# Cross attention of a decoder kernel: scores as 32-row tiles of the array, passes of 4 heads by 512 queries

## The chip, the core and the metric

The kernel runs on one core of a Trainium2 chip. Its time is the device time of one launch in microseconds. TensorE (PE; PEld are its weight loads) multiplies, ScalarE (ACT) applies functions such as the exponential, VectorE (DVE) does elementwise work and GpSimd (POOL) does nearly nothing in the stage that is changed. PSUM, into which PE writes, has eight banks of 512 columns in fp32. A launch took 2955.82 us in the median of 3 runs (2952.52 to 2956.04).

## What is computed

The program is a two-layer decoder over 1024 positions of width 128: linear attention, cross attention, a mixture of experts, an LSTM, a second attention over the same context and a second mixture. Only the cross attention is changed. It has 1024 queries, 6404 context rows and 16 heads of 8 numbers:

```python
q = q.reshape(B, Lq, H, hd).transpose(0, 2, 1, 3)
...
scores = jnp.einsum('bhqd,bhkd->bhqk', q, k) * SCALE
scores = jnp.where(context_mask[:, None, None, :], scores, -jnp.inf)
attn = jax.nn.softmax(scores, axis=-1)
out = jnp.einsum('bhqk,bhkd->bhqd', attn, v)
```

## The kernel before

`cross_attention` first writes the keys to SBUF (`key_rows`), the values (`values`) and the scaled queries, then calls `attend`, which is the part that is changed, and then projects the result. The 6404 context rows make NK = 51 tiles of 128 keys. The 16 heads make NG = 4 groups of G0 = 4. In `key_rows` and `query_rows` each head of a group has 32 partitions: its 8 numbers stand there several times, in high and low parts of fp32, beside two rows that subtract a bound from the score, one for the mask, and zeros. So a score of one head is a product over 32 partitions, and the four heads of a group lie at partitions 0, 32, 64 and 96. A value row has 9 numbers for a head: 8 values and a one, which gives the softmax's denominator.

The loop of `attend` runs over the group g and over NI = 17 iterations i of U0 = 3 key tiles. For each key tile and head:

1. DVE multiplies the key tile of all four heads by a mask (`stage_keys`, L860), so that `key_tile` holds for each head 128 rows with only its own 32 nonzero, and copies the 9 value columns into tiles of 32 (`stage_values`, L864).
2. PE multiplies (`scores`, L693): 128 rows by 128 keys by 1024 queries, in fp32r, as two matmuls of 512 columns into two banks. Three pairs of banks take turns (banks 0 to 5), so the scores of step c wait until the exponentials of step c - 3 are done.
3. ACT takes the exponential of both banks at once (L784), 128 x 1024, into one of twelve SBUF tiles.
4. PE weighs (`weigh`, L703): for a key tile and one half of the queries, four matmuls in fp32, one for each head, with 32 columns of weights each and so each into its own 32 partitions of bank 6 or 7. An fp32 matmul shows as two instructions in the trace.

PE's order is written by hand in `body`: four matmuls of scores (two steps), then four of weigh (one half of a key tile), and so on, with the scores 7 steps ahead. Loops on PE, ACT and DVE are hardware loops (`Fori`). At each of the four group ends `zeros` (L710) closes and opens banks 6 and 7 with matmuls of zeros and DVE copies the sums away (`keep_sums`, L877) while PE waits. After the last group ACT straightens the sums (L797), PE transposes them (L773), and DVE divides by the denominators (L899, L901).

Two branches for scores over a safe bound (`with pe.If(bits > SAFE_BITS)`) are not run with these inputs.

Of the kernel before, what the change touches and what calls it, by code (L numbers as in the profile page):

```python
# [16 lines left out]
F32 = mybir.dt.float32  # L17
F32R = mybir.dt.float32r
# [6 lines left out]
P = 128  # L25
# [610 lines left out]
def attend(nc, kept, ps, a, scaled, guard, attended, flag):  # L636

    key_rows, values, ident = kept["key_rows"], kept["values"], kept["ident"]
    NP = U0 * G0
    BODY = U0 * G0
    SG = NK * G0
    AHEAD = 7
    with ExitStack() as own:
# [7 lines left out]
        packed = exps[NP - 1].rearrange("p (t h r) -> p t h r", h=G0, r=ROW).bitcast(F32R)  # L656

        sums = [values[:, 0:T // ROW, g * G0:(g + 1) * G0, 0:D0] for g in range(NG)]
        inverse = m.sb("inverse", [P, NT, G0])
# [4 lines left out]
        s_key, s_value, s_score, s_exp, s_weighted, s_open = (m.sem(n) for n in ("key_tile", "value_tile", "scores", "exps", "weighted", "opened"))  # L664
        s_closed, s_sums, s_straight, s_back, s_inv, s_norm = (m.sem(n) for n in ("closed", "sums", "sums_straight", "sums_turned", "inverse", "normalised"))
# [11 lines left out]
        with nc.Block() as block:  # L677
# [6 lines left out]
            def _(pe):  # L684
                def scores(g, i, c):
# [11 lines left out]
                def weigh(g, i, n, b):  # L697

                    if b == 0:
                        pe.wait_ge(s_value, g * NK + i * U0 + (n + 1))  # L700
                        pe.wait_ge(s_exp, g * SG + i * BODY + G0 * (n + 1))
# [4 lines left out]
                    if b:  # L706
                        last.then_inc(s_weighted, 1)

                def zeros(b, opening):
                    return nc.tensor.matmul(ps[:, 6 + b, :], ident[:, :], zero[:, :].to_broadcast([P, HALF]), start=opening, stop=not opening,  # L710
                                            skip_group_check=True)

                def body(g, i, last_of_group=False, last=False):
                    for n in range(U0):
                        for b in range(2):
                            weigh(g, i, n, b)
                            if last_of_group and n == U0 - 1 and b:
# [1272 lines left out]
```

## Time and profile before

| | |
|---|---|
| median of 3 runs | 2955.82 us |
| profiled execution, first to last instruction | 2954.9 us |
| first score matmul to last weigh matmul of the loop | 207.1 to 1089.2 us |
| ACTIVATE L784, 816 in all | 1022 ns each |
| granted TensorE clock over the loop | 1.00 |

The profiled execution has one time, its span of 2954.9 us from the first to the last instruction; the median of the runs without a profile is 0.9 us longer. The page's strip of 40 slices shows the program's stages: the cross attention's loop fills slices 4 to 14 of PE and ACT, and the second attention most of slices 19 to 38. All sums below are made against the profiled execution. Busy PE means that a matmul was in its pipeline, and the matmuls overlap, so how long a stream of them takes is read from their starts.

### The profile page before, as it was taken

How to read it: one execution, taken by the hardware profiler on the slowest of the kernel's cores; microseconds unless marked ns; L12 is line 12 of the kernel's file. 1: busy time of each engine (PE TensorE's matmuls, PEld its weight loads, DVE VectorE, ACT ScalarE, POOL GpSimd, SP SyncE). 2: the span in 40 equal slices, each digit the busy share in tenths (PEclk: the TensorE clock that was granted, in tenths of full speed). 3: DMA queues.
4: the chain of work that ended last, by engine and by line, in shares of the span. 5: the costliest groups of instructions: out<-in, count | busy, mean ns of one | idle time of the engine just before them, and what ended most of it. 6: DMA issues, size and time to landing. Idle time of an engine off the chain costs nothing. (4 is left out here: it accounts for less than half of the span.)

```text
span 2954.9 us, 37112 instructions
## 1 busy us (share of the span) xinstructions
PE 2690.9 (91%) x12950; PEld 1790.0 (61%) x12950; DVE 1233.9 (42%) x1969; ACT 2058.4 (70%) x2140; POOL 104.4 (4%) x91
## 2 busy tenths in 40 slices
PE   5849999999999987549999999999999999999979
PEld 3733333333333336417877777777777777778858
DVE  4842222222222226464445445454454544544454
ACT  1539989989989972147777767678677786777831
POOL 0500000000000001100000000000000000000010
PEclk8769999999999997759999999999999999999979
DMA  1100000000000001200000000000000000000020
GB/s 31 35 3 0 0 0 0 0 0 0 0 0 0 0 2 48 54 2 1 1 4 1 1 4 1 4 0 1 4 1 4 0 1 4 1 2 0 1 61 8
DMA packets 37464, 20.83 MB, mean 7 GB/s; under 512 B 14128, under 2 KB 34352, under 8 KB 37232
## 3 DMA queue, kind: packets, MB, share of 16 engines
q1 hardware_dynamic: 37360, 19.31, 2.7%
q8 instruction: 81, 1.33, 0.2%
q14 instruction: 23, 0.19, 0.0%
HBM read 18.78 MB, written 0.52 MB: 7 GB/s over the span
## 5 line engine op out<-in xcount | busy, mean ns | idle before, releaser
L1884 DVE TENSOR_TENSOR hed_exps_low<-hed_exps,hed_exps_high 128x1024 fp32r<-128x1024 f32 x472 | 578.3, 1225 | 765.9 <-ACT hed_exps_high L1702 765.6
L784 ACT ACTIVATE loop_exps<-ps 128x1024 f32<-128x1024 f32 x748 | 728.9, 1022 | 87.3 <-PE ps L693 87.3
L1697 ACT ACTIVATE hed_exps<-ps,hed_minus 128x1024 f32<-128x1024 f32 x472 | 526.5, 1115 | 205.4 <-PE ps L1565 205.3
L1702 ACT ACTIVATE hed_exps_high<-ps,hed_minus 128x1024 fp32r<-128x1024 f32 x472 | 527.1, 1117 | 118.4 <-PE ps L1578 118.0
L693 PEld LDWEIGHTS ps<-loop_query_rows,loop_key_tile 128*128 128x128 f32 x1632 | 275.8, 188 | 376.4 <-ACT loop_exps L784 294.4
L693 PE MATMUL ps<-loop_query_rows,loop_key_tile 128*128 (+1 forms) x1632 | 490.0, 422 | 2.2 <-DVE loop_key_tile L860 2.2
L703 PE MATMUL ps<-loop_exps,loop_value_tile 128*32 128x512 f32 x2992 | 433.6, 604 | 0.2 <-ACT loop_exps L784 0.2
L1565 PE MATMUL ps<-hed_r_media_high,lat_z_cols_high 128*128 128x512 f32 x816 | 340.2, 417 | 39.8 <-ACT hed_exps_high L1702 25.5
L1578 PE MATMUL ps<-hed_exps_low,lat_z_rows_high 128*128 128x512 f32 x944 | 376.0, 398 | 0.0
L1578 PE MATMUL ps<-hed_exps_high,lat_z_rows_low 128*128 128x512 f32 x944 | 373.7, 396 | 0.0
L1578 PE MATMUL ps<-hed_exps_high,lat_z_rows_high 128*128 128x512 f32 x944 | 371.9, 394 | 1.1 <-DVE hed_exps_low L1884 1.1
L1565 PE MATMUL ps<-hed_r_media_low,lat_z_cols_high 128*128 128x512 f32 x816 | 328.4, 402 | 0.0
L1565 PE MATMUL ps<-hed_r_media_high,lat_z_cols_low 128*128 128x512 f32 x816 | 324.3, 397 | 0.0
L864 DVE TENSOR_SCALAR loop_value_tile<-ctx_values 128x36 f32 (+1 forms) x204 | 37.9, 186 | 641.7 <-PE ps L703 641.7
L1565 PEld LDWEIGHTS ps<-hed_r_media_high,lat_z_cols_high 128*128 128x128 f32 x816 | 155.4, 190 | 88.1 <-ACT hed_exps_high L1702 31.2
L1578 PEld LDWEIGHTS ps<-hed_exps_high,lat_z_rows_high 128*128 128x128 f32 x944 | 179.7, 190 | 47.2 <-DVE hed_exps_low L1884 1.5
L1578 PEld LDWEIGHTS ps<-hed_exps_low,lat_z_rows_high 128*128 128x128 f32 x944 | 178.7, 189 | 42.6
L1578 PEld LDWEIGHTS ps<-hed_exps_high,lat_z_rows_low 128*128 128x128 f32 x944 | 179.1, 190 | 39.8
L1565 PEld LDWEIGHTS ps<-hed_r_media_high,lat_z_cols_low 128*128 128x128 f32 x816 | 155.5, 191 | 38.2 <-issue 1.1
L1565 PEld LDWEIGHTS ps<-hed_r_media_low,lat_z_cols_high 128*128 128x128 f32 x816 | 156.1, 191 | 36.2 <-issue 5.0
L860 DVE TENSOR_TENSOR loop_key_tile<-ctx_key_rows,loop_head_rows 128x512 fp32r<-128x512 f32 x204 | 141.3, 693 | 43.3 <-PE ps L693 32.1
L703 PE MATMUL ps<-att_scaled,loop_value_tile 128*32 128x512 f32 x272 | 142.2, 605 | 0.0
(356 smaller groups left out, 2215.4 us busy)
## 6 DMA issues: line engine op xcount, KB each, us to landing
ctxb_rows<-in_ctx SPq DMA_DIRECT2D x16, 192.0 KB, 2.4
mixb_picks_in<-in_picks SPq DMA_DIRECT2D x1, 1024.0 KB, 6.1
mixb_picks_in<-in_picks SPq DMA_DIRECT2D x1, 704.0 KB, 4.3
mixb_w_gate<-in_L_ffn_exp_gate SPq DMA_DIRECT2D x1, 704.0 KB, 5.9
mixb_w_up<-in_L_ffn_exp_up SPq DMA_DIRECT2D x1, 704.0 KB, 7.5
mix_w_down<-in_L_ffn_exp_down SPq DMA_DIRECT2D x1, 704.0 KB, 6.6
x<-in_x SPq DMA_DIRECT2D x1, 512.0 KB, 4.2
lat_w_q<-in_L_xattn_Wq SPq DMA_DIRECT2D x8, 64.0 KB, 2.2
```

The lines of the kernel that those rows point to most:

```text
L693: last = nc.tensor.matmul(ps[:, 2 * (c % 3) + b, :], key_tile[c // G0 % U0][:, c % G0, :], query_rows[:, g, b * HALF:(b + 1) * HALF], star ...
L703: last = nc.tensor.matmul(ps[h * ROW:(h + 1) * ROW, 6 + b, :], value_tile[n][:, h, :], exps[n * G0 + h][:, b * HALF:(b + 1) * HALF], start ...
L784: nc.scalar.activation(exps[c], ps[:, 2 * (c % 3):2 * (c % 3) + 2, :].rearrange("p b c -> p (b c)"), ACT.Exp).then_inc(s_exp, 1)
L860: nc.vector.tensor_tensor(key_tile[n][:, :, :], key_rows[:, g, bass.ds(i * CHUNK + n * P, P)].bitcast(F32).unsqueeze(1).to_broadcast([P, G ...
L864: nc.vector.tensor_scalar(value_tile[n][:, :, 0:D0 + 1], values[:, i * U0 + n, bass.ds(g * G0, G0), :], 1.0, None, ALU.mult).then_inc(s_va ...
L1565: last = nc.tensor.matmul(ps[:, 2 * (t % 2) + c, :], z_cols[zp][:, t * P:(t + 1) * P], group[rp][:, c * HALF:(c + 1) * HALF], start=n == 0 ...
L1578: last = nc.tensor.matmul(ps[:, (4 if t < NM else 6) + c, :], z_rows[zp][:, t, :], e[t % 2][:, c * HALF:(c + 1) * HALF], start=t == first ...
L1697: nc.scalar.activation(exps[t % 2][:, :], pair, ACT.Exp, bias=minus[:, 0:1]).then_inc(s_exp, 1)
L1702: nc.scalar.activation(high[t % 2][:, :], pair, ACT.Exp, bias=minus[:, 0:1]).then_inc(s_high, 1)
L1884: nc.vector.tensor_tensor(low[t % 2][:, :], exps[t % 2][:, :], high[t % 2][:, :].bitcast(F32), ALU.subtract).then_inc(s_low, 1)
```

## The change

The work is cut differently. A pass is now one group of four heads by 512 queries, so there are 8 passes instead of 4 groups. Inside a pass the 51 x 4 products of a key tile with a head stand in one row, and three consecutive ones make a unit u; there are 544 units. The scores of a unit are three matmuls, each with the 32 rows of its own head in both operands, read in place from `key_rows` and `query_rows` (the tiles staged by DVE are gone), into three banks. Two sets of three banks take turns, so unit u waits for the exponentials of unit u - 2. One ACTIVATE takes the exponential of the set, 128 x 1536. The value operand is read in place too, 9 columns wide. A key tile is weighed as soon as the unit that holds its last head has its exponentials; three of four units are followed by such a weighing. The sums of a pass are opened with one matmul of zeros, in the bank that the pass before does not use, two key tiles before that pass ends, and turned while the next pass is running. All loops are unrolled.

```diff
-    NP = U0 * G0
-    BODY = U0 * G0
-    SG = NK * G0
-    AHEAD = 7
+    WIDE = 3
+    UNITS = NK * G0 // WIDE
+    RING = 6
+    NPASS = 2 * NG
+    NU, NTILES = NPASS * UNITS, NPASS * NK
+
+    def slot(c):
+
+        return c // (NK * G0), c // G0 % NK, c % G0
...
-        key_tile = [m.sb(f"key_tile{n}", [P, G0, P], F32R) for n in range(U0)]
-        value_tile = [m.sb(f"value_tile{n}", [P, G0, ROW]) for n in range(U0)]
-
-        exps = [scaled[:, :, :].rearrange("p t c -> p (t c)")] + [m.sb(f"exps{n}", [P, T])[:, :] for n in range(1, NP)]
...
+        exps = m.sb("exps", [P, RING, WIDE, HALF])
+        sums = [m.sb(f"sums{n}", [P, HALF]) for n in range(2)]
...
-                    if not (isinstance(g, int) and g == 0 and isinstance(i, int) and i == 0 and c < 3):
-                        pe.wait_ge(s_exp, g * SG + i * BODY + (c - 2))
-                    if c % G0 == 0:
-                        pe.wait_ge(s_key, g * NK + i * U0 + (c // G0 + 1))
-                    for b in range(2):
-                        last = nc.tensor.matmul(ps[:, 2 * (c % 3) + b, :], key_tile[c // G0 % U0][:, c % G0, :],
-                                                query_rows[:, g, b * HALF:(b + 1) * HALF], start=True, stop=True)
+                def scores(u):
+
+                    if u >= 2:
+                        pe.wait_ge(s_exp, u - 1)
+                    for n in range(WIDE):
+                        p, t, h = slot(WIDE * u + n)
+                        g, b = divmod(p, 2)
+                        rows = slice(h * ROW, (h + 1) * ROW)
+                        last = nc.tensor.matmul(ps[:, WIDE * (u % 2) + n, :], key_rows[rows, g, t * P:(t + 1) * P],
+                                                query_rows[rows, g, b * HALF:(b + 1) * HALF], start=True, stop=True)
                     last.then_inc(s_score, 1)
...
+                def weigh(tile):
+                    p, t = divmod(tile, NK)
+                    g = p // 2
                     for h in range(G0):
-                        last = nc.tensor.matmul(ps[h * ROW:(h + 1) * ROW, 6 + b, :], value_tile[n][:, h, :],
-                                                exps[n * G0 + h][:, b * HALF:(b + 1) * HALF], start=False, stop=False,
+                        c = tile * G0 + h
+                        last = nc.tensor.matmul(ps[h * ROW:h * ROW + D0 + 1, 6 + p % 2, :], values[:, t, g * G0 + h, :],
+                                                exps[:, c // WIDE % RING, c % WIDE, :], start=False, stop=t == NK - 1,
                                                 skip_group_check=True)
...
+                def open_sums(p):
+
+                    if p >= 2:
+                        pe.wait_ge(s_norm, p - 1)
+                    nc.tensor.matmul(ps[:, 6 + p % 2, :], ident[:, :], zero[:, :].to_broadcast([P, HALF]), start=True, stop=False,
+                                     skip_group_check=True)
+
+                def turn_sums(p):
+                    pe.wait_ge(s_sums, p + 1)
+                    for t in range(NT // 2):
+                        last = nc.tensor.transpose(ps[:, 6 + p % 2, t * P:(t + 1) * P], sums[p % 2][:, t * P:(t + 1) * P], ident[:, :])
+                    last.then_inc(s_back, 1)
...
+                pe.wait_ge(s_queries, NG)
+                open_sums(0)
+                for u in range(NU + 2):
+                    if u < NU:
+                        scores(u)
+                    else:
+                        pe.wait_ge(s_exp, u - 1)
+                    for tile in range(NTILES):
+
+                        if (tile * G0 + G0 - 1) // WIDE == u - 2:
+                            p, t = divmod(tile, NK)
+                            if t == 3 and p:
+                                turn_sums(p - 1)
+                            if t == NK - 2 and p + 1 < NPASS:
+                                open_sums(p + 1)
+                            weigh(tile)
+                turn_sums(NPASS - 1)
...
-                        nc.scalar.activation(exps[c], ps[:, 2 * (c % 3):2 * (c % 3) + 2, :].rearrange("p b c -> p (b c)"),
-                                             ACT.Exp).then_inc(s_exp, 1)
...
+                for u in range(NU):
+                    act.wait_ge(s_score, u + 1)
+                    if u >= RING:
+
+                        act.wait_ge(s_weighted, (WIDE * (u - RING) + WIDE - 1) // G0 + 1)
+                    nc.scalar.activation(exps[:, u % RING, :, :], ps[:, WIDE * (u % 2):WIDE * (u % 2) + WIDE, :], ACT.Exp).then_inc(s_exp, 1)
...
+                for p in range(NPASS):
+                    g, b = divmod(p, 2)
+                    dve.wait_ge(s_weighted, (p + 1) * NK)
+                    nc.vector.tensor_copy(sums[p % 2][:, :], ps[:, 6 + p % 2, :]).then_inc(s_sums, 1)
+                    dve.wait_ge(s_back, p + 1)
+                    back = ps[:, 6 + p % 2, :].rearrange("p (t h r) -> p t h r", h=G0, r=ROW)
+                    if p:
+                        dve.wait_ge(s_norm, p)
                     nc.vector.reciprocal(inverse[:, :, :], back[:, :, :, D0]).then_inc(s_inv, 1)
...
```

PE in the middle of the loop, before: rows of one iteration. `loop_exps` and `att_scaled` both hold exponentials, `loop_key_tile` and `loop_value_tile` the staged operands; a row of 32x512 is one head's weigh.

```order
L693 MATMUL ps<-loop_query_rows,loop_key_tile 128x512 [waits loop_exps]
L693 MATMUL ps<-loop_query_rows,loop_key_tile 128x512
L689 ISA
L691 ISA [waits loop_exps]
L693 MATMUL ps<-loop_query_rows,loop_key_tile 128x512 [waits loop_key_tile]
L693 MATMUL ps<-loop_query_rows,loop_key_tile 128x512
L703 MATMUL ps<-loop_exps,loop_value_tile 32x512 x4
```

PE in the middle of a pass, now: the stretch over four units (a repeating pattern of three key tiles).

```order
L702 MATMUL ps<-loop_exps,ctx_values 9x512 x4
L693 MATMUL ps<-loop_query_rows,ctx_key_rows 128x512 [waits loop_exps]
L693 MATMUL ps<-loop_query_rows,ctx_key_rows 128x512 x2
L693 MATMUL ps<-loop_query_rows,ctx_key_rows 128x512 [waits loop_exps]
L693 MATMUL ps<-loop_query_rows,ctx_key_rows 128x512 x2
L702 MATMUL ps<-loop_exps,ctx_values 9x512 x4
L693 MATMUL ps<-loop_query_rows,ctx_key_rows 128x512 [waits loop_exps]
L693 MATMUL ps<-loop_query_rows,ctx_key_rows 128x512 x2
L702 MATMUL ps<-loop_exps,ctx_values 9x512 x4
L693 MATMUL ps<-loop_query_rows,ctx_key_rows 128x512 [waits loop_exps]
L693 MATMUL ps<-loop_query_rows,ctx_key_rows 128x512 x2
L702 MATMUL ps<-loop_exps,ctx_values 9x512 x4
```

Four score matmuls and four weigh matmuls in turn have become three and four, with one place in four units where two groups of three scores stand together; the waits for the staged tiles are gone.

ACT over the loop, before (a piece) and now (all of it).

```order
L784 ACTIVATE loop_exps<-ps 128x1024 [waits loop_weighted]
...
L784 ACTIVATE loop_exps<-ps 128x1024 [waits loop_scores]
```

```order
L767 ACTIVATE loop_exps<-ps 128x1536 [waits loop_scores] x6
L767 ACTIVATE loop_exps<-ps 128x1536 [waits loop_weighted,loop_scores] x538
```

The 816 activations of 1024 columns are now 544 of 1536, each with a wait for the scores and for the weighing that frees its place in the ring.

## Rows read from the trace of the kernel before

**Rows 1.** The page: engines, then the strip of 40 slices
```profile
PE 2690.9 (91%) x12950; PEld 1790.0 (61%) x12950; DVE 1233.9 (42%) x1969; ACT 2058.4 (70%) x2140; POOL 104.4 (4%) x91
PE   5849999999999987549999999999999999999979
ACT  1539989989989972147777767678677786777831
```
**Rows 2.** Groups by line, 207 to 1089 us: busy, mean | idle before, releaser
```profile
L784 ACT ACTIVATE loop_exps<-ps 128x1024 f32<-128x1024 f32 x748 | 728.9, 1022 | 87.3 <-PE ps L693 87.3
L693 PE MATMUL ps<-loop_query_rows,loop_key_tile 128*128 (+1 forms) x1632 | 490.0, 422 | 2.2 <-DVE loop_key_tile L860 2.2
L703 PE MATMUL ps<-loop_exps,loop_value_tile 128*32 128x512 f32 x2992 | 433.6, 604 | 0.2 <-ACT loop_exps L784 0.2
L710 PE MATMUL ps<-loop_zero,ident 128*128 128x512 f32 x28 | 13.8, 615 | 2.2 <-DVE ctx_values L877 2.2
```
**Rows 3.** Timeline of one period: start, length, engine, line, operation, count [idle before]
```profile
402.09 0.76 PEld L693 LDWEIGHTS ps<-loop_query_rows,loop_key_tile 128*128 128x128 f32 x4 [0.84 <-ACT loop_exps L784]
402.09 1.20 PE L693 MATMUL ps<-loop_query_rows,loop_key_tile 128*128 x4
402.85 1.94 ACT L784 ACTIVATE loop_exps<-ps 128x1024 f32<-128x1024 f32 x2 [0.18 <-PE ps L693]
403.21 0.16 PEld L703 LDWEIGHTS ps<-loop_exps,loop_value_tile 128*32 128x32 f32 x8 [0.37 <-issue]
403.21 1.07 PE L703 MATMUL ps<-loop_exps,loop_value_tile 128*32 128x512 f32 x8
404.21 0.19 PEld L693 LDWEIGHTS ps<-loop_query_rows,loop_key_tile 128*128 128x128 f32 x1 [0.84 <-ACT loop_exps L784]
```
**Rows 4.** The same period in narrow windows: single matmuls
```profile
402.43 0.63 PE L693 MATMUL ps<-loop_query_rows,loop_key_tile 128*128 x2
402.89 0.40 PE L693 MATMUL ps<-loop_query_rows,loop_key_tile 128*128 x1
403.21 0.64 PE L703 MATMUL ps<-loop_exps,loop_value_tile 128*32 128x512 f32 x4
403.67 0.61 PE L703 MATMUL ps<-loop_exps,loop_value_tile 128*32 128x512 f32 x4
```
**Rows 5.** Timeline, PE after the last group
```profile
1088.08 1.07 PE L703 MATMUL ps<-loop_exps,loop_value_tile 128*32 128x512 f32 x8
1089.08 1.99 PE L710 MATMUL ps<-loop_zero,ident 128*128 128x512 f32 x4
1090.91 3.85 PE L773 MATMUL ps<-ident,loop_exps 128*128 128x128 f32 x32
```
**Rows 6.** Groups by line and shape, ACT: activations of other widths
```profile
L401 ACT ACTIVATE ctx_key_rows<-ps 128x512 f32 x36 | 18.6, 587 | 0.0
L1040 ACT ACTIVATE mix_w_gate_high<-mixb_w_gate 128x2176 fp32r<-128x2176 f32 x1 | 2.0, 2009 | 0.0
L1040 ACT ACTIVATE mix_w_gate_high<-mixb_w_gate 128x1760 fp32r<-128x1760 f32 x1 | 1.7, 1670 | 0.0
```
**Rows 7.** Timeline, 204 to 212 us: the start of the loop
```profile
205.06 1.23 DVE L824 TENSOR_SCALAR loop_query_rows<-ps 128x1024 f32 x1 [2.17 <-PE ps L673]
207.06 5.04 PE L693 MATMUL ps<-loop_query_rows,loop_key_tile 128*128 128x512 f32 x12 [2.15 <-DVE loop_key_tile L860]
208.32 1.02 ACT L784 ACTIVATE att_scaled<-ps 128x1024 f32<-128x1024 f32 x1 [20.71 <-PE ps L693]
```
**Rows 8.** DVE at the stage's end, and a copy of 512 columns
```profile
1095.19 0.36 DVE L899 RECIPROCAL loop_inverse<-ps 128x32 f32<-128x32 f32 x1
1095.58 0.42 DVE L901 TENSOR_TENSOR att_scaled<-ps,loop_inverse 128x256 f32<-128x256 f32 x1
L631 DVE COPY prj_turned<-ps 128x512 f32<-128x512 f32 x1 | 0.7, 691 | 0.0
```
**Rows 9.** Stretches: length, busy PE, PEld, DVE, ACT, POOL, PEclk, DMA
```profile
209.00:1088.50 879.50, 877.10 (x4917) 343.46 (x4919) 180.77 (x414) 790.75 (x816) 0.00 (x0) 1.00 0.00 0
57.80:78.30 20.50, 11.70 (x33) 8.64 (x33) 9.57 (x16) 2.55 (x6) 5.40 (x8) 0.50 0.45 48
```

More of the change, by code:

```diff
@@ L705, in weigh @@
                                                 skip_group_check=True)
[L706 to L717, printed above, removed]
-                                for bank in range(2):
-                                    closed = zeros(bank, False)
-                                closed.then_inc(s_closed, 1)
-                            for step in range(n * G0 + AHEAD + 2 * b, n * G0 + AHEAD + 2 * b + 2):
-                                if step < BODY:
-                                    scores(g, i, step)
-                                elif not last_of_group:
-                                    scores(g, i + 1, step - BODY)
-                                elif not last:
-                                    scores(g + 1, 0, step - BODY)
@@ L729, in open_sums @@
-                def open_sums():
-                    for bank in range(2):
-                        opened = zeros(bank, True)
-                    opened.then_inc(s_open, 1)
-                def group(g, last=False):
-                    with pe.Fori(0, NI - 1) as i:
-                        body(g, i)
-                    body(g, NI - 1, last_of_group=True, last=last)
+                    last.then_inc(s_weighted, 1)
+                def open_sums(p):
[3 more added lines that the diff above has]
+                                     skip_group_check=True)
@@ L759, in _ @@
                         turn_queries(x_turned)
-                for c in range(AHEAD):
-                    scores(0, 0, c)
-                open_sums()
-                with pe.Fori(0, NG - 1) as g:
-                    group(g)
-                    pe.wait_ge(s_sums, g + 1)
-                    open_sums()
-                group(NG - 1, last=True)
-                for g in range(NG):
-                    pe.wait_ge(s_straight, g + 1)
-                    for t in range(NT):
-                        last = nc.tensor.transpose(ps[:, 2 * g + t // 4, (t % 4) * P:(t % 4 + 1) * P],
-                                                   exps[1 + g][:, t * P:(t + 1) * P], ident[:, :])
-                    last.then_inc(s_back, 1)
+                pe.wait_ge(s_queries, NG)
@@ L777, in _ @@
+                turn_sums(NPASS - 1)
             @block.scalar
             def _(act):
-                def body(g, i, first=False):
-                    for c in range(BODY):
-                        act.wait_ge(s_score, g * SG + i * BODY + (c + 1))
-                        if c % G0 == 0 and not first:
-                            act.wait_ge(s_weighted, g * NK + i * U0 + (c // G0 - 2))
-                        nc.scalar.activation(exps[c], ps[:, 2 * (c % 3):2 * (c % 3) + 2, :].rearrange("p b c -> p (b c)"),
-                                             ACT.Exp).then_inc(s_exp, 1)
@@ L787, in _ @@
-                body(0, 0, first=True)
-                with act.Fori(1, NI) as i:
-                    body(0, i)
-                with act.Fori(1, NG) as g:
-                    with act.Fori(0, NI) as i:
-                        body(g, i)
-                act.wait_ge(s_weighted, NG * NK)
-                for g in range(NG):
-                    act.wait_ge(s_sums, g + 1)
-                    nc.scalar.activation(exps[1 + g].rearrange("p (n h d) -> p n h d", h=G0, d=D0), sums[g], ACT.Copy).then_inc(s_straight, 1)
+                for u in range(NU):
[3 more added lines that the diff above has]
+                    nc.scalar.activation(exps[:, u % RING, :, :], ps[:, WIDE * (u % 2):WIDE * (u % 2) + WIDE, :], ACT.Exp).then_inc(s_exp, 1)
@@ L801, in _ @@
                 step = stepper(dve)
-                for tile in value_tile:
-                    step(nc.vector.memset(tile[:, :, :], 0.0), s_set, wait=False)
                 step(nc.vector.memset(zero[:, :], 0.0), s_set)
```

60 lines of the change are left out of this document (10 added, 50 removed).

## The prediction

> **What bounds the kernel now.** First the page's strip: where the cross attention's loop runs (slices 4 to 14) PE is at 9 in every slice and ACT at 8 or 9, so both are candidates and the strip alone can't tell [rows 1]. Then the groups of that stretch: ACT waited 87.3 us for the score matmuls, PE's matmuls practically for nobody (2.2 us) [rows 2]. So PE sets the pace and ACT is not far behind. The timeline of one period shows why. Scores begin at 402.09 and again at 404.21, so two score steps and half a weighing of a key tile's 1024 queries take 2.12 us, in which ACT has 1.94 us of work and waits 0.18 [rows 3]. The 0.84 us put down to ACT before PEld's first load is no bound: the PE row beside it has no idle time, it was weighing. There are 408 such periods: 865 us. The 16 matmuls of zeros add 14 us, each of two instructions: the last four instructions fill the time from 1089.08 to the transposes at 1090.91, which without a load of 0.11 is 0.43 us for one and 0.87 for a matmul [rows 5]. Together 879; the loop runs from 207.06 to 1088.08 + 1.07 = 1089.15, 882 us.
>
> **Pieces of a period.** From the starts of single matmuls [rows 4]: the first score matmul starts at 402.09, the second at 402.43, the fourth at 402.89. So a stream of 512 fp32r columns takes (402.89 - 402.43)/2 = 0.23 us, and the first one 0.34, of which 0.11 is its weight load. The fourth stream ends at 402.89 + 0.23 = 403.12 and the weigh load begins at 403.21 [rows 3]: 0.09 us to empty the array at a change of tiling. Scores of four: 0.11 + 4 x 0.23 + 0.09 = 1.12. The weighing takes the rest, 404.21 - 403.21 = 1.00, its own 0.09 included. In it four matmuls of about 0.6 us all lie inside 0.64 us, and the next four start 0.46 later; a single instruction of zeros over the whole array takes 0.43. So four 32-column tiles of the array do run at once and cost what one does. That is the nearest evidence for the question on which this change turns: no row shows 32-row tiles.
>
> **Scores as row tiles.** 1632 score matmuls stay 1632 [rows 2]; each now uses a quarter of the array's rows, and the three of a unit use different quarters and different banks. The unknown cost is bounded from both sides. Best, they overlap as the column tiles do: 0.11 + 0.23 + 2 x 0.01 + 0.09 = 0.45 us for a unit. Worst by the rows of today, one after another: 0.11 + 3 x 0.23 + 0.09 = 0.89. I take 0.45, as the column tiles are the nearest row. The Trainium skill (TensorE: Matmul & The Clock Gate, Part 3) gives 3.07 times the speed for four row tiles of 512 columns, where perfect overlap would give 4; by that, four streams of 0.23 would take 0.30, three no more, and a unit 0.50. No run here shows it yet.
>
> **Four units, three key tiles** (the pattern in which PE's rows now repeat). PE: three times 0.45 + 1.00, and one group of scores more that directly follows another, without a change of tiling and with its loads beside the streams before it, 0.25 to 0.45: at most 4.80 us. The same work took 3 x 2.12 = 6.36 before.
>
> **ACT.** 1022 ns for 1024 columns and 587 for 512 give 0.85 ns a column, and 2009 against 1670 for 2176 and 1760 columns 0.815 [rows 6]. Back to back a 1024 costs 1.94 - 1.02 = 0.92 start to start. A 1536 adds 512 x 0.833 = 0.427: 1.45 us long, 1.347 start to start (1.337 to 1.355 by either slope). Four take 5.39. So ACT becomes the bound, with PE at 4.8 of 5.39. Total 544 x 1.347 = 733 us. The reading of three banks instead of two has no row; a bank's border costs nothing that the slope from one bank to two shows. If the 1.5 wider one cost 1.5 times the 0.92 it would be 1.38, 751 in all, 18 us more, which the range covers.
>
> The Trainium skill (TensorEngine Tiling, PSUM Bottleneck) says the same of this case in general: tiling speeds up TensorE but not the reading of PSUM, which may become the limit. If it weren't so, PE's 136 x 4.80 = 653 us would count.
>
> **Two sets of banks instead of three.** Unit u may only start when exponential u - 2 is done. If ACT runs without a gap, exponential u - 2 ends 1.45 after its start and exponential u starts 2.69 after it. Between lie 0.05 for the semaphore, the scores (0.11 + 0.25 + 0.16 until the last result is in PSUM, the 0.16 from a matmul's 0.40 against its stream of 0.23) and 0.05: 0.62, and 2.07 < 2.69, so 0.62 us of slack. A unit with weighing takes PE 1.45 against ACT's 1.35, three in a row lose 0.30 of that slack, and the fourth gives it back. It holds, with 0.3 us to spare. What uses it up are the passes' edges: an opening (0.11 + 0.87 + 0.09 = 1.07 us) and four transposes (0.11 each [rows 5], with load and change 0.64), both queued on PE ahead of a weighing and the next scores. At seven of each, less the 0.3, ACT stands 7 x (0.77 + 0.34) = 8 us. The waits of the transposes for DVE's copy cost nothing: the copy (0.69 [rows 8]) starts at the pass's end, the transposes three key tiles later (5.4 us).
>
> **DVE's staging** (204 x 0.69 and 204 x 0.19 us) goes, and with it nothing of the path: it was hidden. The wait that goes at each group's end, PE for DVE's copies, is 2.2 us for all [rows 2]. The weigh matmuls with 9 columns instead of 32 stream the same 512 columns: nothing. The unrolled code has PE fetch more instructions; no row prices it, other unrolled stages show PE at 9 in the strip [rows 1], so I take nothing.
>
> **Start and end.** Queries are ready at 206.28 [rows 7]. Before, PE started at 207.06, after the first staged keys, and the first exponential at 208.32. Now a matmul of zeros comes first, at the lower clock, where everything takes double: 0.05 + 0.21 + 1.74 + 0.1, then scores of 0.9 with hops: first exponential at 209.3. It runs 733 + 8 + 0.1 to 950.4; the last weighing adds 1.1: 951.5. Then the copy 0.74, four transposes 0.76, reciprocal (a quarter of the queries of one now: at most 0.3) and product 0.35 with hops: 953.6. Before, the last product ended at 1095.58 + 0.42 = 1096.0 [rows 8]. Difference: 142.4 us, of which 138 lie in the loop (882 to 744, start included) and the rest is the shorter end (no straightening, 4 transposes instead of 32). From 2955.8 that gives **2813 us**.
>
> **Rivals.**
> *A, as above:* 2813; own range 2797 to 2832.
> *B, the matmuls overlap but the weight loads follow each other.* Each load is 128 columns, 0.11 us. For it: the four score loads fill 0.76 us [rows 3]. Against it: the four loads of the weighing take 0.16 us for eight [rows 3]. A unit then costs 0.45 + 0.21, with weighing 1.66; three of them and one of 0.5 to 0.7 are 5.6 us against ACT's 5.39: 136 x 5.6 = 762 and the edges 14: loop 776, that is 2847. The Trainium skill (TensorE: Matmul & The Clock Gate, LDWEIGHTS) says that a load's time goes by its columns, not its rows, so that a load of 32 rows by 128 columns takes the same as a full one; here that is 0.11 each, and it decides nothing unless they queue.
> *C, the row tiles run one after another.* Three times 0.89 + 1.00 and 0.69 are 6.36, exactly today's. ACT waits again. 865, the 8 zeros (7) and transposes (4): 876 instead of 882, the end saves 3: 2947. Two sets of banks don't hurt there, since PE is the limit.
> *D, slower: the granted clock falls in the loop.* It is 1.00 (2.4 GHz) over the whole loop today [rows 9] with PE's streams 1.79 of 2.12 us. Then they are (3 x 1.10 + 0.25)/5.39, two thirds, and a third of the rows and a quarter of the weigh's columns idle in them. For it: a stretch at 57.8 us with PE 57% busy has 0.50 [rows 9]. Against it: PE never pauses over 0.5 us. At the lower level (1.2 GHz) all of PE's 4.80 doubles: 136 x 9.6 = 1306 us of loop, 3370 in all. It would be slower than before as soon as a quarter of the loop ran so: 142 / (1306 - 744).
>
> **Chances.** A 0.69, B 0.14, C 0.09, D 0.08. What this kernel's measurement can tell from no change is 0.2%, 6 us. C's 2947 lies 9 us below today, so two parts in three of it count as the same: faster 0.69 + 0.14 + 0.03 = 0.86, same 0.06, slower 0.08. The range reaches from A's low end to beyond B, 2797 to 2868, and leaves out C and D.
>
> **What would show it.** A: ACTIVATE 1.45 us, starts 1.35 apart, nearly never waiting, 544 of them in 741 us; the three score matmuls of a unit start within 0.03 us of each other; PE waits for ACT in three units of four or in the fourth; PEclk 1.00. B: starts 0.1 apart, ACT idle some 40 us. C: starts 0.23 apart, ACT idle 140. D: PEclk under 1 between 211 and 950. The ACTIVATE longer than 1.5 us, or PE standing at its instruction queue, would make me wrong in another way.

## The result, and the profile after

The changed kernel takes 2803.87 us in the median of 4 runs (2802.05 to 2807.51) against 2954.24 before (the three runs above, whose median is 2955.82, and a fourth of 2952.67): 0.949 of it, with an interval of 0.9476 to 0.9503. It is 150 us faster; 142 were forecast. Repeated twice later, beside the kernel before, it took 0.9491 and 0.9483 of that one's time.

The page of the changed kernel, for the same lines as [rows 1] and [rows 2] (the engines, the strip of 40 slices, then groups: busy us, mean ns, idle before and its releaser):

```profile
PE 2456.8 (88%) x12934; PEld 1591.3 (57%) x12934; DVE 1055.9 (38%) x1558; ACT 1997.9 (71%) x1864; POOL 104.2 (4%) x91
PE   4748888888888693499999999999999999999979
ACT  1529999999999612477678677676786777768731
PEclk8859999999999896599999999999999999999979
L767 ACT ACTIVATE loop_exps<-ps 128x1536 f32<-128x1536 f32 x544 | 733.4, 1711 | 26.6 <-PE ps L693 26.5
L693 PE MATMUL ps<-loop_query_rows,ctx_key_rows 32*128 32x512 f32 x1632 | 274.9, 498 | 81.9 <-ACT loop_exps L767 79.8
L702 PE MATMUL ps<-loop_exps,ctx_values 128*9 128x512 f32 x3264 | 428.4, 597 | 0.3 <-ACT loop_exps L767 0.3
```

In the loop PE and ACT have changed places. ACT is at 9 in each of the loop's slices (4 to 13) and waits 26.6 us for PE, 21.5 of them before the first exponential; before the change it waited 87.3 plus 20.7 at the start. PE has fallen to 8 and now waits 80 us for ACT, where [rows 2] had 2.2 for all causes. The strip of the clock is at 9 in these slices.

The timeline of five microseconds in the middle of a pass, beside [rows 3]:

```profile
500.58 0.19 PEld L693 LDWEIGHTS ps<-loop_query_rows,ctx_key_rows 32*128 32x128 f32 x3 [0.86 <-ACT loop_exps L767]
500.58 0.50 PE L693 MATMUL ps<-loop_query_rows,ctx_key_rows 32*128 32x512 f32 x3
501.01 0.12 PEld L702 LDWEIGHTS ps<-loop_exps,ctx_values 128*9 128x9 f32 x8 [0.24 <-issue]
501.01 1.05 PE L702 MATMUL ps<-loop_exps,ctx_values 128*9 128x512 f32 x8
501.99 0.19 PEld L693 LDWEIGHTS ps<-loop_query_rows,ctx_key_rows 32*128 32x128 f32 x3 [0.86 <-ACT loop_exps L767]
...
503.40 0.50 PE L693 MATMUL ps<-loop_query_rows,ctx_key_rows 32*128 32x512 f32 x3
504.61 0.51 PE L693 MATMUL ps<-loop_query_rows,ctx_key_rows 32*128 32x512 f32 x3 [0.71 <-ACT loop_exps L767]
```

Three loads fill 0.19 us where four filled 0.76; three matmuls fill 0.50 where four filled 1.20. The row tiles run at once, three starts within 7 ns. A unit's scores with the change of tiling take 501.01 - 500.58 = 0.43 us, the weighing 501.99 - 501.01 = 0.98. In the unit without a weighing PE stands 0.71 us until an exponential is done: the bound is ACT.

**Where the 150 us come from.** Between the barriers around `attend` the stage took 910.0 us before (186.2 to 1096.2) and takes 764.8 now (184.1 to 948.9): 145.2. The rest of the 150 (6.7 us in this pair of traces) lies in stages that the change does not touch. Everything outside this stage took 2044.9 us in the trace before, 2038.2 in the one after, and between 2032.7 and 2048.1 in the eleven traces of the experiments, with no order in them, so a difference of this size between two traces can be chance. It isn't shown that all of it is: the medians put the gain at 150.4, 148.8 and 150.4 us in three comparisons, where the stage gains 145.2, 146.3 and 144.9, and of the kernel before there is only one trace.

### The profile page after: what moved, and what is told of

Same layout as the page of the kernel before. It is cut to its first block and busy times, and to the rows that moved or that the text cites. A ratio compares the mean times of both kernels' runs of the same rounds, so it can differ in the third digit from the quotient of the medians.

```text
span 2803.0 us, 33231 instructions
## 1 busy us (share of the span) xinstructions
PE 2456.8 (88%) x12934; PEld 1591.3 (57%) x12934; DVE 1055.9 (38%) x1558; ACT 1997.9 (71%) x1864; POOL 104.2 (4%) x91
## 5 line engine op out<-in xcount | busy, mean ns | idle before, releaser
L1817 DVE TENSOR_TENSOR hed_exps_low<-hed_exps,hed_exps_high 128x1024 fp32r<-128x1024 f32 x472 | 578.4, 1225 | 764.0 <-ACT hed_exps_high L1635 763.7
L767 ACT ACTIVATE loop_exps<-ps 128x1536 f32<-128x1536 f32 x544 | 733.4, 1711 | 26.6 <-PE ps L693 26.5
L702 PE MATMUL ps<-loop_exps,ctx_values 128*9 128x512 f32 x3264 | 428.4, 597 | 0.3 <-ACT loop_exps L767 0.3
L693 PEld LDWEIGHTS ps<-loop_query_rows,ctx_key_rows 32*128 32x128 f32 x1632 | 102.8, 182 | 476.4 <-ACT loop_exps L767 460.2
L693 PE MATMUL ps<-loop_query_rows,ctx_key_rows 32*128 32x512 f32 x1632 | 274.9, 498 | 81.9 <-ACT loop_exps L767 79.8
L1089 ACT ACTIVATE mixb_silu<-ps 128x1024 f32<-128x1024 f32 (+1 forms) x31 | 31.9, 1029 | 127.2 <-PE ps L1013 127.2
L702 PEld LDWEIGHTS ps<-loop_exps,ctx_values 128*9 128x9 f32 x3264 | 48.4, 88 | 105.0 <-issue 103.0
```

The source lines that it names most:

```text
L693: last = nc.tensor.matmul(ps[:, WIDE * (u % 2) + n, :], key_rows[rows, g, t * P:(t + 1) * P], query_rows[rows, g, b * HALF:(b + 1) * HALF] ...
L702: last = nc.tensor.matmul(ps[h * ROW:h * ROW + D0 + 1, 6 + p % 2, :], values[:, t, g * G0 + h, :], exps[:, c // WIDE % RING, c % WIDE, :], ...
L767: nc.scalar.activation(exps[:, u % RING, :, :], ps[:, WIDE * (u % 2):WIDE * (u % 2) + WIDE, :], ACT.Exp).then_inc(s_exp, 1)
L1089: nc.scalar.activation(silu[n % 2][0:k, :], bank[0:k, 0:T], ACT.Silu).then_inc(s_silu, 1)
L1817: nc.vector.tensor_tensor(low[t % 2][:, :], exps[t % 2][:, :], high[t % 2][:, :].bitcast(F32), ALU.subtract).then_inc(s_low, 1)
```

## Experiments

Nine kernels (e1 to e9) in three groups of runs, each beside the kernel before, two of them also beside the changed one (a2, a3). Each ratio is to the kernel before in the same group, whose medians were 2955.33 (a2, e5, e3, e4), 2953.06 (e1, e2, e6) and 2954.86 us (a3, e7, e9, e8). In the table the stage is the time between the two barriers, and a pass is the time of 68 exponentials (one eighth of the loop), both of the profiled execution. In all runs of e1 and e8 the granted clock was lower (0.83 to 0.91 as the mean of a run, against 0.94 to 0.95 in the others) and the times scatter widely, so for these two the median is given with its range and no ratio.

| kernel | us, median | ratio to before, interval | stage us | a pass us |
|---|---|---|---|---|
| before | 2954.24 | | 910.0 | |
| changed | 2803.87 | 0.949, 0.9476 to 0.9503 | 764.8 | 92.11 |
| a2, changed again | 2806.52 | 0.9491, 0.9473 to 0.9509 | 763.7 | 92.11 |
| e5, zeros gone from passes 2 to 7 | 2798.60 | 0.9475, 0.9455 to 0.9495 | 758.5 | 91.50 |
| e3, two banks in three sets | 2828.01 | 0.9580, 0.9560 to 0.9599 | 786.5 | 94.83 |
| e4, two thirds of the exponentials | 2687.43 | 0.9092, 0.9075 to 0.9110 | 646.2 | 77.44 |
| e1, one quarter of the rows for all | 3121.47 (3027.97 to 3212.61) | | 1081.7 | 191.6 to 108.8 |
| e2, whole array | 2940.22 | 0.9957, 0.9940 to 0.9974 | 894.2 | 108.6 |
| e6, before with row tiles alone | 2839.82 | 0.9614, 0.9593 to 0.9636 | 796.6 | |
| a3, changed again | 2804.47 | 0.9483, 0.9464 to 0.9501 | 765.1 | 92.11 |
| e7, no zeros | 2801.97 | 0.9482, 0.9464 to 0.9500 | 758.0 | 91.49 |
| e9, no zeros, transposes in the gap | 2799.11 | 0.9468, 0.9453 to 0.9484 | 757.7 | 91.35 |
| e8, e1 with the array warm first | 3218.79 (3033.81 to 3299.62) | | 1170.2 | 198.2 to 108.8 |

### Is it the row tiles? e2 and e6

e2 is the change without its row tiles:

```diff
-                        rows = slice(h * ROW, (h + 1) * ROW)
+                        rows = slice(0, P)
```

> The score matmuls take all 128 rows in place (the scores of the four heads are summed, so the softmax is another one). Passes, banks, unit size, exponentials and order as in the changed kernel: the change without its row tiles. Theory (row tiles carry the gain): 0.89 for a unit's scores as before the change, about 2925 us, and the three-bank exponentials and the passes by themselves bring 25 to 30 us of the 150. Rival (the passes and the wide exponentials carry it): under 2850.

It took 2940 us, 0.9957 of before: the same within 2%, though the interval leaves out 1. Its timeline:

```profile
500.27 0.53 PEld L693 LDWEIGHTS ps<-loop_query_rows,ctx_key_rows 128*128 128x128 f32 x3 [0.86 <-ACT loop_exps L767]
500.27 0.97 PE L693 MATMUL ps<-loop_query_rows,ctx_key_rows 128*128 128x512 f32 x3
501.17 0.12 PEld L702 LDWEIGHTS ps<-loop_exps,ctx_values 128*9 128x9 f32 x8 [0.37 <-issue]
502.15 0.53 PEld L693 LDWEIGHTS ps<-loop_query_rows,ctx_key_rows 128*128 128x128 f32 x3 [0.86 <-ACT loop_exps L767]
L767 ACT ACTIVATE loop_exps<-ps 128x1536 f32<-128x1536 f32 x544 | 760.8, 1452 | 128.6 <-PE ps L693 128.6
```

A unit's scores take 501.17 - 500.27 = 0.90 instead of 0.43, and ACT waits 128.6 us again. So of the stage's 145 us the row tiles carry 129 (894.2 to 764.8), and the passes, the operands in place and the wide exponentials carry 16 while PE is the bound. I had expected 25 to 30 for those and 2925 us in all.

e6 goes the other way, the kernel before with row tiles as the only change to the scores. What comes with them is that the keys are no longer staged by DVE and that PE's loops are unrolled:

```diff
-                        last = nc.tensor.matmul(ps[:, 2 * (c % 3) + b, :], key_tile[c // G0 % U0][:, c % G0, :],
-                                                query_rows[:, g, b * HALF:(b + 1) * HALF], start=True, stop=True)
+                        rows = slice(c % G0 * ROW, (c % G0 + 1) * ROW)
+                        last = nc.tensor.matmul(ps[:, 2 * (c % 3) + b, :], key_rows[rows, g, i * CHUNK + c // G0 * P:i * CHUNK + (c // G0 + 1) * P],
+                                                query_rows[rows, g, b * HALF:(b + 1) * HALF], start=True, stop=True)
```

> The kernel before with row tiles read in place as the only change (scores of 32 rows from the kept keys and queries, staging of keys by VectorE gone, TensorE's loops unrolled because such an operand needs a fixed address); groups of 4 heads by 1024 queries, exponentials of two banks in three sets and zeros at the group ends stay. Two matmuls of one head follow each other and share their rows, so of four only the middle two overlap: 0.11 + 3 x 0.23 + 0.09 = 0.89 instead of 1.12, period 1.89 us instead of 2.12, 771 and 14 of zeros: 97 us less than before, 2857. Rival (no overlap behind a matmul of the same rows): 2954. Rival 2 (all four overlap but for the bank pairs, ScalarE's 1.84 sets the period): 2836.

```profile
499.21 5.77 ACT L784 ACTIVATE loop_exps<-ps 128x1024 f32<-128x1024 f32 x6
501.19 0.90 PE L692 MATMUL ps<-loop_query_rows,ctx_key_rows 32*128 32x512 f32 x4
502.02 0.16 PEld L702 LDWEIGHTS ps<-loop_exps,loop_value_tile 128*32 128x32 f32 x8 [0.36 <-DVE loop_value_tile L864]
503.02 0.91 PE L692 MATMUL ps<-loop_query_rows,ctx_key_rows 32*128 32x512 f32 x4
L784 ACT ACTIVATE loop_exps<-ps 128x1024 f32<-128x1024 f32 x748 | 704.6, 1183 | 17.2 <-PE ps L692 17.2
```

2840 us: my 2857 was too high and the second rival's 2836 right. A period is 503.02 - 501.19 = 1.83 us, two exponentials at 0.92, which follow each other without idle time, and ACT's wait is down to 17.2 us. The four score matmuls take 0.83 us with load and change of tiling where [rows 3] had 1.12. They could perhaps take less: the third of them waits for an exponential, and in the trace its weight load starts 0.04 us after that one is done in practically every period (400 of 408). So row tiles alone bring 113 us in the frame of before, and that is all they can bring there, because ACT sets the pace from then on. What the rest of the change is worth depends on which engine is the limit: passes and wide exponentials bring 16 us of the stage without row tiles and 32 with them (796.6 to 764.8).

### Must the tiles differ? e1

```diff
-                        rows = slice(h * ROW, (h + 1) * ROW)
+                        rows = slice(0, ROW)
```

> All three score matmuls of a unit read the 32 rows of the first head (so the scores of the other three heads are left out and the first's stand in their place). Same instructions, same sizes, same banks; only the quarter of the array's rows is the same for all. Theory (the gain is the overlap of different row tiles): the three streams follow one another, a unit's scores take 0.89 instead of 0.44, four units 3 x (0.89 + 0.98) + 0.69 = 6.3 us, 857 in all and 2925 us for the kernel. Rival (the gain is that 32 rows stream or load faster than 128, overlap or not): within 10 us of 2804.

It was far slower than the theory said, with 3028 to 3213 us in four runs. Two stretches of its loop (length, busy PE, PEld, DVE, ACT, POOL, granted clock, DMA), then PE and ACT in the first, and PE in the second:

```profile
212.00:620.00 408.00, 408.00 (x1272) 136.22 (x1271) 1.93 (x4) 199.99 (x142) 0.00 (x0) 0.50 0.00 0
625.00:1260.00 635.00, 635.00 (x3614) 234.56 (x3607) 6.20 (x15) 555.87 (x398) 0.00 (x0) 1.00 0.00 1
500.91 2.92 PE L693 MATMUL ps<-loop_query_rows,ctx_key_rows 32*128 32x512 f32 x6
502.59 2.79 ACT L767 ACTIVATE loop_exps<-ps 128x1536 f32<-128x1536 f32 x2 [1.95 <-PE ps L693]
701.34 0.97 PE L693 MATMUL ps<-loop_query_rows,ctx_key_rows 32*128 32x512 f32 x3
702.24 1.04 PE L702 MATMUL ps<-loop_exps,ctx_values 128*9 128x512 f32 x8
```

From 624 us on all is as the theory says: 702.24 - 701.34 = 0.90 for three matmuls of 32 rows, as long as e2's three over the whole array, and 108.8 us a pass as in e2. So 32 rows do not stream faster than 128; what counts is that the rows differ. Before 624 the granted clock was 0.50 (1.2 GHz), the level that rival D of the prediction is about: a pass took 191.6 and 198.2 us. It did not fall there. The other kernels except e8 are at this level too when their first scores are ready to start, and are at 1.00 by 220 us; e1 stayed at it for 415 us of its loop.

### Does a warm start keep the clock up? e8

e8 is e1 with 40 matmuls over the whole array ahead of its loop:

```diff
+                for _ in range(40):
+                    nc.tensor.matmul(ps[:, 7, :], key_rows[:, 0, 0:P], query_rows[:, 0, 0:HALF], start=True, stop=True)
                 open_sums(0)
```

> The version in which all three score matmuls of a unit read the 32 rows of the first head (the other heads' scores are left out), with 40 matmuls over the whole array ahead of the loop. In the run without them the granted clock stayed at 0.50 from the stage's start until 624 us and was 1.00 from there to the end of the loop. Theory (streams of one quarter of the rows hold the upper clock but seldom raise it): the clock is 1.00 for the whole loop, 108.8 us a pass, and the kernel takes 2931 + 12 for the added matmuls = 2943 us, with little scatter. Rival (such streams also let the clock fall): stretches at 0.50 in the loop, over 3000 us.

The theory falls. The 40 matmuls raised the clock, and it was lost again within 6 us of the loop's start:

```profile
221.97 0.96 PE L693 MATMUL ps<-loop_query_rows,ctx_key_rows 32*128 32x512 f32 x3 [0.84 <-ACT loop_exps L769]
223.31 0.97 PE L693 MATMUL ps<-loop_query_rows,ctx_key_rows 32*128 32x512 f32 x3 [0.38 <-ACT loop_exps L769]
212.00:224.00 12.00, 10.78 (x44) 7.47 (x42) 0.00 (x0) 3.53 (x3) 0.00 (x0) 1.00 0.00 0
225.00:810.00 585.00, 585.00 (x1825) 194.84 (x1825) 2.48 (x6) 287.05 (x202) 0.00 (x0) 0.50 0.00 0
815.00:1350.00 535.00, 535.00 (x3046) 197.53 (x3038) 5.51 (x14) 467.94 (x336) 0.00 (x0) 1.00 0.00 1
```

The loop began at 219.5, the clock fell to 0.50 at 224.8 and came back at 811.9, with the same pattern of instructions all the while and PE's row busy in every microsecond of both stretches. Just before the fall PE had waited 0.84 and 0.38 us for the first exponentials. Whether these waits made it fall isn't shown; the changed kernel's PE waits 0.71 us in every four units and keeps the upper level. What held it down afterwards was no idle time. So a loop whose scores use one quarter of the rows, one matmul after the other, with weighings of nine columns, can sit at either level for hundreds of microseconds. The kernels with different rows (the changed one in three traces, e3, e4, e5, e6, e7, e9) and e2 with all rows were at 0.99 to 1.00 over their loops, once they had reached the upper level at the start. Why the clock came up at 624 us in e1 and at 812 in e8, and how near the changed kernel is to the border, stays open.

### Is ACT the bound? e4 and e3

e4 takes two of a unit's three banks; the third part of the weights is a constant one, so a third of the exponentials is left out (GpSimd writes the ones ahead of the loop):

```diff
-                    nc.scalar.activation(exps[:, u % RING, :, :], ps[:, WIDE * (u % 2):WIDE * (u % 2) + WIDE, :], ACT.Exp).then_inc(s_exp, 1)
+                    nc.scalar.activation(exps[:, u % RING, 0:2, :], ps[:, WIDE * (u % 2):WIDE * (u % 2) + 2, :], ACT.Exp).then_inc(s_exp, 1)
```

> ScalarE takes the exponential of two of a unit's three banks only (the third part of the weights is a constant one, so a third of the exponentials is left out); TensorE does all it did. Theory (ScalarE is the bound, TensorE has a floor of 3 x 1.41 + 0.64 = 4.87 us for four units): 136 x 4.87 = 662, and 7 x 1.7 for openings and transposes, which then all count: 674 instead of 738, so 2740 us. Rival (ScalarE's wait for the scores and TensorE's wait for the exponentials form a chain that doesn't shrink with ScalarE's work alone): over 2780.

```profile
499.73 0.73 PE L693 MATMUL ps<-loop_query_rows,ctx_key_rows 32*128 32x512 f32 x6
500.39 1.05 PE L702 MATMUL ps<-loop_exps,ctx_values 128*9 128x512 f32 x8
501.80 1.04 PE L702 MATMUL ps<-loop_exps,ctx_values 128*9 128x512 f32 x8
503.22 1.04 PE L702 MATMUL ps<-loop_exps,ctx_values 128*9 128x512 f32 x8
504.19 0.70 PE L693 MATMUL ps<-loop_query_rows,ctx_key_rows 32*128 32x512 f32 x4
L772 ACT ACTIVATE loop_exps<-ps 128x1024 f32<-128x1024 f32 x544 | 528.4, 1024 | 113.1 <-PE ps L693 113.1
```

2687 us, 119 less than the changed kernel beside it, and ACT waits 113 us: the theory holds and its floor was too high. I had counted the unit without a weighing at 0.64 us, which holds a wait for ACT; six score matmuls in a row take 0.66 with load and change (499.73 to 500.39), so the second three add 0.23. PE's floor is 2 x 1.41 + 0.66 + 0.98 = 4.46 us for four units, against ACT's 5.37.

e3 keeps everything but the width of the exponential and what hangs on it, three sets of two banks and a longer ring:

```diff
-    WIDE = 3
+    WIDE = 2
...
-                    if u >= 2:
-                        pe.wait_ge(s_exp, u - 1)
+                    if u >= SETS:
+                        pe.wait_ge(s_exp, u - SETS + 1)
```

> Row tiles and passes as in the changed kernel, but exponentials of two banks (1024 columns) in three sets: 816 instead of 544. Theory (ScalarE sets the pace, 0.92 us for 1024 columns and 1.343 for 1536): 751 instead of 731 us of exponentials, less some stalls at the edges since a third set gives slack: 2804 + 20 - 4 = 2820. Rival (TensorE's order sets the pace, with the score and weigh groups): 408 pairs of units at 0.43 + 0.98 + 0.25 = 1.66 us, 677, and a time of 2750. Rival 2 (wide exponentials bring most of the gain): over 2880.

2828 us where 2820 was expected, both rivals far off. The stage is 22 us longer than the changed kernel's: 816 x 0.917 exceeds 544 x 1.343 by 18 (in this trace the exponentials end 0.917 us apart), and the passes' edges bring the other 4. The third set does not pay for these edges as I had thought: a pass takes 94.83 us where 102 x 0.917 is 93.5, so an edge costs 1.3 us, against 0.76 in the changed kernel. With e6 this splits the 32 us above: 22 are the wider exponentials (786.5 to 764.8) and 10 the passes (796.6 to 786.5).

### What do the passes' edges cost? e5, e7, e9

The changed kernel at the end of its first pass:

```profile
299.54 0.51 PE L693 MATMUL ps<-loop_query_rows,ctx_key_rows 32*128 32x512 f32 x3
299.98 1.13 PE L711 MATMUL ps<-loop_zero,ident 128*128 128x512 f32 x2
301.04 1.05 PE L702 MATMUL ps<-loop_exps,ctx_values 128*9 128x512 f32 x8
302.01 0.51 PE L693 MATMUL ps<-loop_query_rows,ctx_key_rows 32*128 32x512 f32 x3
302.56 6.89 ACT L767 ACTIVATE loop_exps<-ps 128x1536 f32<-128x1536 f32 x5 [0.45 <-PE ps L693]
```

The zeros stand ahead of a weighing and of the scores behind it, 301.04 - 299.98 = 1.06 us (1.07 in the prediction), and one exponential starts 2.35 us after the last instead of 1.33. It ends only 0.56 us late, as the ends are 1.90 apart instead of 1.343: ACT's idle time in the row is 0.45, because in a long run the records overlap (see step 4 of the account below). e5 lets the first key tile of a pass open the bank:

```diff
-                                                exps[:, c // WIDE % RING, c % WIDE, :], start=False, stop=t == NK - 1,
+                                                exps[:, c // WIDE % RING, c % WIDE, :], start=t == 0 and p > 1, stop=t == NK - 1,
```

> The changed kernel once more, beside the others on the same chip. Both theories: 2804 us, within 0.2%. Its trace also tells how much the stages that the change does not touch vary from execution to execution: in the first pair of traces they were 6.7 us shorter after the change, and if that is chance this trace will show another amount; if it comes with the new program, it will show 5 to 8 us again.

> The matmuls of zeros go: the first key tile of a pass opens its bank by its own start flag (passes 2 to 7), and the zeros of passes 0 and 1 come behind the first two units of scores instead of ahead of them. Theory (ScalarE sets the pace and the openings are what it stands for, 1.0 us at each of seven, and 2 us at the start): 9 us less than the changed kernel, 2795, and no interval over 1.5 us between the starts of two exponentials after 216 us. Rival (the stall at a pass's edge comes from the change of pass itself, the waits for the sums): the 2.3 us intervals stay, 2802.

The changed kernel came out at 2806.52, and what lies outside the stage took 2041.0 us in its trace, 3.9 less than before: neither the 6.7 of the first pair nor nothing, so the amount varies between executions of one program. In e5 a pass went from 92.11 to 91.50 us, and the intervals of 2.35 are gone. But an interval of 1.8 came in their place a few units later, where the transposes stand. It looks like a new stall and is none: there the ends of the exponentials are 1.36, 1.41 and 1.41 us apart instead of 1.343, 0.15 us too much in all, and at the same place of the changed kernel's pass they are 1.36, 1.41 and 1.41 too, though no interval of starts is over 1.41. The transposes cost the same in both; only the starts show them differently, since without zeros the records are long when the transposes come (1.88 us against 1.50). The medians differ by 8 us, with ratios whose intervals overlap; the stage is 5.2 us shorter than a2's.

e7 has no zeros at all, VectorE clears the two banks at the stage's start. e9 moves the transposes besides:

```diff
+                    if (u - 2) % UNITS == 8 and u > UNITS:
+                        turn_sums((u - 2) // UNITS - 1)
                     for tile in range(NTILES):
...
-                            if t == 3 and p:
-                                turn_sums(p - 1)
```

> The changed kernel beside the two below on the same chip: 2804 to 2806 us, and 764 us between the barriers of the attention loop's stage.

> As the one above, with the transposes left ahead of the fourth key tile. Both theories: 91.5 us for a pass and one interval of 1.8 us in each; the start gains 3 us on the version that kept two matmuls of zeros: 731 to 732 us from the first exponential to the last.

> No zeros at all (VectorE clears banks 6 and 7 while TensorE turns the queries, each pass opens its bank by its first key tile's start flag), and the four transposes of a pass's sums stand where TensorE waits anyway, behind the one unit in four that no weighing follows. Theory (the changed kernel's loop is 730 us of exponentials at 1.343 each, the rest is the passes' edges and the cold start): a pass takes 68 x 1.343 = 91.3 us instead of 92.1, no interval between two exponentials over 1.45 us from pass 1 on, the start is 3 us shorter: 9 us less than the changed kernel, 2796. Rival (the transposes cost the same wherever they stand, since TensorE has no slack): a pass takes 91.5 and an interval of 1.8 us stays in each.

```profile
L765 ACT ACTIVATE loop_exps<-ps 128x1536 f32<-128x1536 f32 x544 | 731.2, 1874 | 21.7 <-PE ps L693 21.7
307.86 0.50 PE L693 MATMUL ps<-loop_query_rows,ctx_key_rows 32*128 32x512 f32 x3 [0.64 <-ACT loop_exps L765]
```

(Both rows are of e9; the second shows PE's wait in one unit of four, the kind of gap into which the transposes go.) e7 came out as expected: 91.49 us for a pass, one interval of 1.8 us in each, and 731.7 us from the first start of an exponential to the last. In e9 each pass takes 91.35 us, 1.343 for a unit, no interval from pass 1 on is over 1.38, and ACT's 21.7 us of waiting are practically those before its first exponential. Its median is 5.4 us under that of the changed kernel beside it, and its slowest run is under the other's median; the intervals of the ratios still overlap, so it is better by the trace (stage 757.7 against 765.1) and only likely by the measured times. The start gained 1.9 of the 3 us that I expected: from the stage's barrier to the first exponential it is 21.1 us instead of 23.0, but the same three long intervals follow (2.23, 2.55 and 1.64 us in e9). With seven edges of 0.76 that makes 7.2 of the stage's 7.4 us.

## Why the prediction was right, and where it was not

1. **Who sets the pace, before.** Right: with only the scores' tiling changed back (e2) the 0.90 us and ACT's waits come back.
2. **Scores as row tiles, 0.45 for a unit.** Right: 0.43. The evidence was the column tiles of [rows 4], taken over to row tiles. The Trainium skill (TensorE: Matmul & The Clock Gate, Part 3) says that row tiles run at the same time, and the trace agrees: all three matmuls lie in the 0.50 us that one takes.
3. **Four units in at most 4.80 us of PE.** Right, with 4.46 by e4 (a pass of 77.44 us there, less 1.7 for its edge, is 17 times 4.46).
4. **ACT at 1.347.** Right in the sum, by another split. Starts are 1.331 apart and ends 1.343, so the records' lengths grow by 0.012 each, from 1.45 to 1.92 us. The prediction had named an ACTIVATE longer than 1.5 us as a sign of being wrong in another way; the mean is 1.71, and the ends show that the length isn't the cost:

```profile
L767 ACT ACTIVATE loop_exps<-ps x544: 1444/1744/1922, 207.0 to 943.6; 128x1536 f32<-128x1536 f32 x182
```

   (one line of the changed kernel: shortest, middle and longest ns.) What ACT finishes is one unit in 1.343 us, e9's 91.35/68. Three banks cost no more per column than two (1.343 for 1536 columns, 0.917 for 1024). The Trainium skill (TensorEngine Tiling, PSUM Bottleneck) says that with a faster TensorE the copying out of PSUM may become the bottleneck, and e4 agrees as far as ACT goes: with a third less for ACT to read and to exponentiate the kernel gains 119 us. No run here tells the reading from the exponential.
5. **The slack of two sets, 0.3 us to spare.** This step missed. The records show none to spare: in the last third of a pass a unit's scores are ready 0.05 us before the exponential once in four, and it starts 0.03 late. The step had ACT's end 1.45 after its start; in a long run it comes 1.9 after. It cost nothing: the ends stay 1.343 apart, since the unit without a weighing gives back just enough.
6. **The passes' edges, 8 us.** A term that was too big: a pass takes 0.76 us more than in e9, 5 us for seven. By the ends of the exponentials an opening costs 0.61 to 0.62, not 0.77, and four transposes 0.15, not 0.34 (e5 and e7 against e9 give 0.15 and 0.14). The interval of 2.35 us between starts overstates the opening.
7. **Start and end.** The first exponential came 2.9 us after the queries (forecast 3.0) and the end took 3.2 (forecast 3.2). Three intervals of 2.2, 2.6 and 1.6 us behind the first exponentials, where the clock is still at the lower level, were not in the sum: 2.4 us.

```profile
207.00 5.48 ACT L767 ACTIVATE loop_exps<-ps 128x1536 f32<-128x1536 f32 x4 [21.53 <-PE ps L693]
209.84 0.80 PE L693 MATMUL ps<-loop_query_rows,ctx_key_rows 32*128 32x512 f32 x3 [0.55 <-ACT loop_exps L767]
210.57 1.90 PE L702 MATMUL ps<-loop_exps,ctx_values 128*9 128x512 f32 x8
945.57 1.05 PE L702 MATMUL ps<-loop_exps,ctx_values 128*9 128x512 f32 x8 [0.30 <-ACT loop_exps L767]
948.41 0.29 DVE L833 TENSOR_TENSOR att_scaled<-ps,loop_inverse 128x128 f32<-128x128 f32 x1
```

   (start and end of the stage: a weighing takes 1.90 us at the lower clock, 1.05 at the upper.)
8. **The sum.** 142.4 us were forecast for the stage, 145.2 measured. That it is so near is in part luck: the exponentials came 2.2 us under their term (730.6 for 733) and the edges 2.5 under theirs, while 2.4 at the start were missing. The rest of the 150 lies outside the stage and was no part of the forecast.
9. **The rivals.** B is out: the loads overlap. C is out, but e1 and e2 show its price: e2 took 2940 us, 7 less than the 2947 given for it. D didn't come, but the reason given against it, that PE never pauses over 0.5 us, was wrong twice: the changed kernel's PE pauses 0.71 us in every four units at 1.00, and in e1 and e8 PE's row was busy without a gap at 0.50. D's price is by its own terms 2813 + 1306 - 744 = 3375, not 3370.

## What to carry to other kernels

Where a contraction has 32 rows and the heads lie at different quarters, read the operands in place and let matmuls of different quarters follow each other into different banks: three of them cost what one costs here (four were not tried), and the staging goes. Then look at once for the next bound (here ScalarE, 5.37 us for four units against TensorE's floor of 4.46), and give it fewer, wider instructions. Work that stands at the edge of a stretch should go where the engine waits anyway. What it costs is read from the ends of the limiting engine's instructions, not from the intervals between their starts.

## What was not expected of the hardware

- The granted clock stayed at 0.50 for 415 and 587 us with PE's row busy in practically every microsecond, when the scores' streams used one quarter of the rows at a time (e1, which began its loop there, and e8, which fell to it 5.3 us after its loop began). With three quarters at once, or all 128 rows, it stayed up. The Trainium skill (TensorE: Matmul & The Clock Gate, Part 1) ties the clock to how busy the engine has been; a busy row of the profile was no assurance of it here.
- Back to back, records of 128 x 1536 activations from PSUM grow by 12 ns each, from 1.45 to 1.92 us, and stay about there: starts are 1.331 us apart and ends 1.343. Neither the length nor the interval of starts is then the engine's pace.
- Four score matmuls of which two neighbours share their rows took 0.83 us with load and change of tiling and a wait for ACT in it (e6), less than the 0.89 of three full streams.
